# Four constant adds per tile from VectorE to GpSimd, and the two first factors of a low-rank layer applied in turn

## What was changed

Four adds of a constant or of a residual leave VectorE for GpSimd, for each of the two tiles: `f1_lnb` and `f2_b2` to the residual, `s_bo` to `xl`, and `xl` to the residual ahead of the last experts. Each starts once the normalised tile that reads its operand is there, and signals `added` or is waited for through it; GpSimd has 8 more steps. The 128x512 product of U1 and V1 is gone, with its copy, and its weight columns (f2_v1 has 128 columns instead of 512). Instead each tile multiplies its tokens by U1, repeated four times over the 128 output rows, copies the result, and multiplies 32 rows of it by 32 rows of V1, for each quarter of the hidden features, into four different banks. All ORDER strings are new, and FILLS has 81 products instead of 65 at other places.

```diff
@@ -44,7 +44,7 @@
 ...
            ("l2_wk", P), ("l2_bk", 1), ("l2_wv", P), ("l2_wq", P), ("l2_last", 1),
-           ("f2_u1", P), ("f2_v1", F), ("f2_u2", F), ("f2_v2", P), ("f2_b1", FC),
+           ("f2_u1", P), ("f2_v1", P), ("f2_u2", F), ("f2_v2", P), ("f2_b1", FC),
            ("l3_gl", 1), ("l3_bl", 1), ("l3_gate", 1),
@@ -71,21 +71,22 @@
 ...
 ORDER = {
 ...
-    "pool": ("BBAABAABBAABABABBABAB"),
+    "pool": ("BBAABAAABBBAABABAABBBAABAABBB"),
 }
 
-FILLS = [("A", 0, 0, 7), ("A", 0, 1, 5), ("A", 0, 2, 1), ("A", 0, 3, 6), ("A", 2, 2, 1),
-         ("A", 2, 3, 1), ("A", 3, 0, 1), ("A", 4, 1, 1), ("A", 4, 2, 1), ("A", 5, 0, 1),
-         ("A", 5, 1, 1), ("A", 6, 10, 1), ("A", 6, 9, 1), ("A", 7, 0, 5), ("A", 7, 9, 5),
-         ("A", 8, 0, 5), ("B", 5, 0, 2), ("B", 5, 3, 4), ("B", 9, 0, 1), ("B", 9, 1, 1),
-         ("B", 9, 2, 3), ("B", 9, 3, 1), ("B", 11, 0, 3), ("B", 11, 4, 2), ("B", 11, 5, 1),
-         ("B", 11, 8, 2), ("B", 12, 0, 2)]
+FILLS = [("A", 0, 0, 5), ("A", 0, 1, 1), ("A", 0, 2, 3), ("A", 0, 3, 8), ("A", 2, 2, 1),
+         ("A", 2, 3, 1), ("A", 2, 4, 4), ("A", 2, 5, 2), ("A", 3, 0, 2), ("A", 5, 0, 2),
+         ("A", 5, 3, 2), ("A", 5, 1, 3), ("A", 6, 0, 1), ("A", 6, 8, 1), ("A", 7, 0, 3),
+         ("A", 7, 2, 1), ("A", 7, 4, 3), ("A", 7, 9, 7), ("A", 8, 0, 1), ("B", 4, 19, 1),
+         ("B", 5, 0, 1), ("B", 5, 2, 3), ("B", 5, 4, 1), ("B", 9, 0, 2), ("B", 9, 2, 5),
+         ("B", 9, 3, 2), ("B", 10, 3, 1), ("B", 11, 0, 4), ("B", 11, 4, 5), ("B", 11, 9, 1),
+         ("B", 12, 4, 4)]
 
@@ -138,7 +139,7 @@
 ...
 
-        uv1, uv2, v3c = f0_w[:, 0:F], f0_w[:, F:2 * F], f0_w[:, 2 * F:2 * F + T * H3 * D3]
+        uv2, v3c = f0_w[:, F:2 * F], f0_w[:, 2 * F:2 * F + T * H3 * D3]
 
@@ -163,7 +164,7 @@
 ...
         hT = ebuf
-        lrh = pT
+        lrh, lrp = pT, [b[:, 1024:1024 + P] for b in pT]
         cw, cwT = each("cw", [P, P]), each("cwT", [P, P])
@@ -216,6 +217,7 @@
 ...
                                                                 ("var_ready", "rstd_ready", "xn_ready", "xnT_psum", "xnT_ready")]
+        added, xl_ready = [[sem(f"{n}{t}") for t in range(T)] for n in ("added", "xl_ready")]
         post_var, post_rstd = [[sem(f"{n}{t}") for t in range(T)] for n in ("post_var", "post_rstd")]
@@ -252,8 +254,8 @@
 ...
 
-                ch.link(dve.tensor_scalar(tok(xl, t), tok(x_res, t), mv[:, t, 0:1], rstd1[:, t:t + 1],
-                                          ALU.subtract, ALU.mult))
+                dve.tensor_scalar(tok(xl, t), tok(x_res, t), mv[:, t, 0:1], rstd1[:, t:t + 1],
+                                  ALU.subtract, ALU.mult).then_inc(xl_ready[t], 1)
 
@@ -300,8 +302,11 @@
 ...
                     keep_busy(pe, b[3], times)
-                elif isinstance(s, (OneHead, LowRank)):
+                elif isinstance(s, OneHead):
                     keep_busy(pe, b[3], times)
+                elif isinstance(s, LowRank):
+                    assert i != 2
+                    keep_busy(pe, b[2], times)
                 elif isinstance(s, Experts):
@@ -452,7 +457,6 @@
 ...
                     ins.then_inc(v2_psum, 1)
-                    pe.matmul(b2[:, :], W("f2_u1"), W("f2_v1"), start=True, stop=True).then_inc(uv_psum, 1)
                     pe.matmul(b3[:, 0:P], W("s_bv"), W("s_wo"), start=True, stop=True).then_inc(bo_psum, 1)
@@ -470,8 +474,6 @@
 ...
                     act.activation(k2T[:, :], b0[:, 0:NK], ACT.Identity, bias=W("l2_bk")).then_inc(k2_ready, 1)
-                    act.wait_ge(uv_psum, 1)
-                    act.copy(uv1[:, :], b2[:, :]).then_inc(uv_ready, 1)
                 elif i == 1:
@@ -490,10 +492,10 @@
 ...
                 else:
-                    dve.wait_ge(uv_psum, 2)
+                    dve.wait_ge(uv_psum, 1)
                     dve.tensor_copy(uv2[:, :], b1[:, :]).then_inc(uv_ready, 1)
                     dve.wait_ge(S2.a_ready, 2)
-                    dve.wait_ge(uv_ready, 2)
+                    dve.wait_ge(uv_ready, 1)
                     dve.sem_inc(s.side.free, 1)
@@ -558,7 +560,7 @@
 ...
                         "act": (0, 1, 19) + (tuple(range(2, E + 1)) if s.wide else (3,)), "dve": (0, 1, 30) + tuple(range(2, n)) + (31,) if M is M1 else tuple(range(n)),
-                        "pool": ((1, n - 1, 31) if M is M1 else (n - 1,) if M is M0 else ())}
+                        "pool": ((0, 1, n - 1, 31) if M is M1 else (n - 1,) if M is M0 else (0,))}
                 s.hb = (0, E, E * (1 + FC))[M.k]
@@ -674,6 +676,8 @@
 ...
                     dve.wait_ge(cw_ready[t], s.M.k + 1)
+                    if s.M is M3:
+                        dve.wait_ge(added[t], 4)
                 if e:
@@ -695,6 +699,7 @@
 ...
                 if i == 31:
+                    dve.wait_ge(added[t], 1)
                     ch.after()
@@ -703,13 +708,6 @@
 ...
                     s.route(dve, ch)
-                    if M is M3:
-
-                        ch.link(dve.tensor_tensor(s.into, s.into, tok(xl, t), ALU.add))
-                    if M is M1:
-
-                        dve.wait_ge(in_third, 16)
-                        ch.link(dve.tensor_tensor(tok(x_res, t), tok(x_res, t), W("f1_lnb"), ALU.add))
                     return
@@ -785,6 +783,14 @@
 ...
                 M, t = s.M, s.t
+                if i == 0:
+
+                    pool.wait_ge(xn_ready[t], M.n + 1)
+                    if M is M1:
+                        pool.wait_ge(in_third, 16)
+                    pool.tensor_tensor(tok(x_res, t), tok(x_res, t), W("f1_lnb") if M is M1 else tok(xl, t),
+                                       ALU.add).then_inc(added[t], 1)
+                    return
                 if i == 1 and M is M1:
@@ -965,6 +971,8 @@
 ...
                     into = tok(xl if A is LS else x_res, t)
+                    if A is LS:
+                        dve.wait_ge(added[t], 3)
                     ch.after()
@@ -1014,6 +1022,12 @@
 ...
             def pool(s, pool, order, i):
+                if i == 10:
+
+                    pool.wait_ge(xl_ready[s.t], 1)
+                    pool.wait_ge(bo_ready, 1)
+                    pool.tensor_tensor(tok(xl, s.t), tok(xl, s.t), W("s_bo"), ALU.add).then_inc(added[s.t], 1)
+                    return
                 norm_pool(pool, order, s.A.n + 1, s.t)
@@ -1269,7 +1283,7 @@
 ...
         class HeadsLS(Heads):
-            on = {"pe": (0, 1, 2, 4, 5, 7, 6, 9), "act": (0, 1, 10, 2, 3, 4, 5), "dve": (0, 1, 10, 2, 3, 5, 6, 7, 9), "pool": (9,)}
+            on = {"pe": (0, 1, 2, 4, 5, 7, 6, 9), "act": (0, 1, 10, 2, 3, 4, 5), "dve": (0, 1, 2, 3, 5, 6, 7, 9), "pool": (10, 9)}
 
@@ -1320,11 +1334,6 @@
 ...
 
-                if part:
-                    dve.wait_ge(bo_ready, 1)
-                    ch.after()
-                    ch.link(dve.tensor_tensor(tok(xl, s.t), tok(xl, s.t), W("s_bo"), ALU.add))
-                    return
                 dve.wait_ge(LS.k_psum[s.t], LS.k)
@@ -1353,27 +1362,37 @@
 ...
         class LowRank(Stage):
-            on = {"pe": (0, 1, 2), "act": (0, 1), "dve": (0, 1, 2), "pool": (2,)}
+            on = {"pe": (0, 3, 1, 2), "act": (0, 3, 1), "dve": (0, 2), "pool": (0, 2)}
 
 ...
                 s.side, s.before, s.t = side, side.enter(), t
-                s.bn, s.h, s.o = side.b[0], bank[side.b[1]], bank[side.b[2]][:, 0:P]
+                s.bn, s.o, s.low = side.b[0], bank[side.b[0]][:, P:2 * P], bank[side.b[3]][:, P:2 * P]
+
+            def h(s, c):
+
+                return bank[s.side.b[c]][:, 0:P]
 
 ...
                     norm_pe(pe, 5, t, s.bn)
+                elif i == 3:
+                    pe.wait_ge(xnT_ready[t], 6)
+                    pe.wait_ge(in_rest, 16)
+                    pe.matmul(s.low, W("f2_u1"), tok(xnT, t), start=True, stop=True).then_inc(lr_h_psum[t], 1)
                 elif i == 1:
-                    pe.wait_ge(xnT_ready[t], 6)
-                    pe.wait_ge(uv_ready, 2)
+
+                    pe.wait_ge(lr_h_ready[t], 1)
                     for c in range(FC):
-                        ins = pe.matmul(s.h[:, c * P:(c + 1) * P], uv1[:, c * P:(c + 1) * P], tok(xnT, t), start=True, stop=True)
+                        r = slice(c * RANK, (c + 1) * RANK)
+                        ins = pe.matmul(s.h(c), W("f2_v1")[r, :], lrp[t][r, :], start=True, stop=True)
                     ins.then_inc(lr_h_psum[t], 1)
                 else:
+                    pe.wait_ge(uv_ready, 1)
                     for c in range(FC):
-                        pe.wait_ge(lr_h_ready[t], c + 1)
+                        pe.wait_ge(lr_h_ready[t], c + 2)
                         ins = pe.matmul(s.o, lrh[s.t][:, c * P:(c + 1) * P], uv2[:, c * P:(c + 1) * P],
@@ -1381,28 +1400,32 @@
 ...
                     norm_act(act, 5, s.t, s.bn)
+                elif i == 3:
+                    act.wait_ge(lr_h_psum[s.t], 1)
+                    act.copy(lrp[s.t], s.low).then_inc(lr_h_ready[s.t], 1)
                 elif i == 1:
-                    act.wait_ge(lr_h_psum[s.t], 1)
```

(29 more changed lines are left out.)

## The computation

```python
# layer 1, feed-forward: mixture of 8 experts, the two best; a norm behind it
y = layernorm(moe(h), ln_w, ln_b)          # x = x + y   (ln_b is a constant add: f1_lnb)
# layer 2, feed-forward: low rank
h = gelu_tanh(h @ U1 @ V1 + b1)            # U1: 128x32, V1: 32x512
y = h @ U2 @ V2 + b2                       # U2: 512x32, V2: 32x128; x = x + y  (b2: f2_b2)
# layer 3, feed-forward: a transformer block on h = layernorm(x)
a = h + attention(layernorm(h)) @ wo + bo  # 16 heads of 8     (bo: s_bo, with bv @ wo in it)
y = a + experts(layernorm(a))              # 8 experts, best one; x = x + y
```

## Where the time went without the edit

| what | value |
|---|---|
| time, median of 3 runs | 189.64 us (187.31 to 196.76) |
| the profiled execution's own time | 188.37 us |
| its span, slowest core (core 0) | 186.6 us |
| spans and mean granted clocks of the others | 181.9 us at 1.000 (core 3) to 185.9 us at 0.972 (core 6) |
| PE (TensorE matmul) busy | 165.5 us, 89%, 1364 instructions |
| DVE (VectorE) busy | 102.7 us, 55%, 315 instructions |
| ACT (ScalarE) busy | 107.7 us, 58%, 349 instructions |
| POOL (GpSimd) busy | 17.0 us, 9%, 36 instructions |
| chain that ended last | PE 57%, ACT 15%, DVE 14%, DMA 6%, issue 3%, POOL 2% |

### One profiled run, no edit

How to read it: one execution, slowest core, us unless ns; L and a number is a source line. 1 busy time by engine, 2 the same in 40 slices (tenths; PEclk the granted TensorE clock), 3 DMA queues, 4 the chain that set the end, 5 groups by cost and what they waited for, 6 DMA issues and landing times.

```text
span 186.6 us, 3722 instructions; the slowest of 8 cores (181.9 to 186.6 us)
## 1 busy us (share of the span) xinstructions
PE 165.5 (89%) x1364; PEld 146.4 (78%) x1364; DVE 102.7 (55%) x315; ACT 107.7 (58%) x349; POOL 17.0 (9%) x36
## 2 busy tenths in 40 slices
PE   7866999789799999999988997998679689999993
PEld 7856768567689899999856776696466589999992
DVE  4457446899965637225465547996823725410222
ACT  2112474443767548456738499754593895595650
POOL 1325000110010101002022100011020100100000
PEclk9998899999999999999999999999966999999999
DMA  4899999999400000000000000000000000000000
GB/s 129 233 259 342 352 335 322 345 346 351 190 0 4 0 4 2 0 0 4 0 0 4 0 2 0 4 2 0 4 0 0 0 5 0 0 4 0 4 0 28
DMA packets 2985, 15.26 MB, mean 82 GB/s; under 512 B 459, under 2 KB 1560, under 8 KB 2072
## 3 DMA queue, kind: packets, MB, share of 16 engines
q1 hardware_dynamic: 2392, 14.63, 24.0%
q10 hardware_dynamic: 576, 0.40, 0.8%
HBM read 14.89 MB, written 0.13 MB: 81 GB/s over the span
## 4 chain that ended last, share of the span: by engine, by line
PE 57%; ACT 15%; DVE 14%; DMA 6%; issue 3%; POOL 2%; ACTq 1%; DVEq 0%
PE psum L595 16%; PE psum L600 15%; ACT ebuf L935 7%; DMA mask_i<-in_mask 6%; PE psum L873 3%; DVE x_res L681 3%; PE psum L1204 2%; PE psum L891 2%; PE psum L908 2%; ACT ebuf L666 2%; PE psum L1086 2%; PE psum L1068 2%; PE psum L1286 1%; DVE mx L991 1%; DVE ebuf L999 1%
## 5 line engine op out<-in xcount | busy, mean ns | idle before, releaser
L666 ACT ACTIVATE ebuf<-psum,small 128x128 f32<-128x128 f32 x144 | 40.0, 379 | 19.4 <-PE psum L595 19.4
L600 PE MATMUL psum<-f_w,ebuf 128*128 128x128 f32 x288 | 37.5, 277 | 0.1
L595 PE MATMUL psum<-xnT,f_w 128*128 128x128 f32 x288 | 37.1, 277 | 0.0
L600 PEld LDWEIGHTS psum<-f_w,ebuf 128*128 128x128 f32 x288 | 34.7, 192 | 1.2 <-ACT ebuf L666 0.8
L595 PEld LDWEIGHTS psum<-xnT,f_w 128*128 128x128 f32 x288 | 34.4, 192 | 0.0
L288 PE MATMUL psum<-warm 128*128 128x128 f32 x142 | 24.2, 311 | 1.5 <-DVE warm L1475 1.2
L288 PEld LDWEIGHTS psum<-warm 128*128 128x128 f32 x142 | 21.4, 221 | 3.6 <-issue 1.3
L681 DVE SCALAR_TENSOR_TENSOR x_res<-psum,cw,x_res 128x128 f32<-128x128 f32 x32 | 10.9, 349 | 18.3 <-PE psum L600 17.9
L935 ACT ACTIVATE ebuf<-psum,mx 128x128 f32<-128x128 f32 (+1 forms) x48 | 17.9, 412 | 4.4 <-DVE mx L993 4.2
L263 POOL TENSOR_TENSOR rstd<-ve,mhalf 128x1 f32<-128x1 f32 x18 | 11.1, 617 | 85.2 <-DVE ve L247 75.6
L873 PE MATMUL psum<-small,ebuf 128*77 128x128 f32 (+1 forms) x64 | 9.6, 297 | 4.3 <-ACT ebuf L935 4.0
(11 more groups left out here) (200 smaller groups left out, 257.5 us busy)
## 6 DMA issues: line engine op xcount, KB each, us to landing
f_w<-in_f SPq DMA_DIRECT2D x4, 2048.0 KB, 30.4
l_w<-in_l SPq DMA_DIRECT2D x4, 512.0 KB, 13.7
small<-in_small SPq DMA_DIRECT2D x1, 1437.5 KB, 28.8
f_w<-in_f SPq DMA_DIRECT2D x1, 1024.0 KB, 9.1
l_w<-in_l SPq DMA_DIRECT2D x1, 1024.0 KB, 30.0
small<-in_third SPq DMA_DIRECT2D x1, 212.0 KB, 14.9
small<-in_first ACTq DMA_DIRECT2D x1, 205.5 KB, 3.4
out_x<-x_res SPq DMA_DIRECT2D x2, 64.0 KB, 1.6
```

What stands on the lines that cost most here:

```text
L595: ins = pe.matmul(s.hidden(k), s.w1(k // M.fc, k % M.fc), tok(xnT, s.t), start=True, stop=True)
L600: ins = pe.matmul(s.y_at(e), s.h_at(e, c), s.w2(e, c), start=(c == 0), stop=(c == s.M.fc - 1))
L666: act.activation(s.h_at(k // M.fc, k % M.fc), s.hidden(k), M.func, bias=W(M.b1)[:, k:k + 1]).then_inc(hT_ready[t], 1)
```

## Forecast, written ahead of the run

TensorE busy without a gap from 60 to 90 us, then chains of short dependent steps on all engines to 152 us. 189.6 - 1.0 (edits and order) - 1.9 (clock) is 186.7 us, range 183.5 to 190.3.

## Measured

The kernel now needs 1.0% less time.

The changed kernel takes 185.62 us (median of 4 runs, 185.4 to 185.81) against 188.73 us for the kernel before. The ratio is 0.9896 with a 95% interval of 0.9866 to 0.9926, about 2.0 us off; it puts the kernel before at about 187.6 us. In some runs of either kernel one die or both show a lower granted clock and the time is longer: such runs are left out of the ratios and of the time with the swap and the outputs undone, and on the chip of the first four experiments, where nearly all runs were such (0.91 to 0.95 from 60 to 90 us on one die), the cores of the other die, called the better die, are compared. Run again on another chip the changed kernel took 185.38 against 186.92 us, ratio 0.9916 (0.9891 to 0.994).

A forecast was written before the change was run, and what follows sets the result against it.

The forecast's parts named there:

- the clock was to give 1.9 us: Granted clock kept whole by denser warm work, chance one in two, worth up to 4.7 us: -1.9 us on average.
- the rest 1.0: All terms without the clock: -0.86 -0.29 +0.3 +0.4, about -0.5 us, and another -0.5 for the new order.
- The product of the two first factors goes: 0.86 us, all of it gained: The 128x512 product leaves the stretch in which TensorE has no gap: 0.86 us, all gained.
- The new low-rank steps come to near zero in the chain: Low-rank stage: 0.64 us of TensorE goes per tile; a product, a ScalarE copy and two handoffs come; counted as 0.
- The 0.91 us taken for the four full products: Low-rank stage: each of four full products taken as 0.91 us, to become four row quarters estimated at 0.27 us.
- The constant adds cost 0.3 us in all on GpSimd and give 0.29 us on VectorE: One of eight adds is in the chain, 0.29 us gained; GpSimd adds of 0.5 to 0.6 us cost 0.3 in all.
- Sixteen more warm products delay by 0.4 us; the order gives 0.5 us: Sixteen extra products, 3.5 us of TensorE mostly in waits, allowed 0.4 us of delay; the new order given -0.5 us.
- The denser warm work before and in the last attention may keep the clock whole, one chance in two: Last attention: whole clock, one chance in two, worth up to the 4.7 us between cores, -1.9 us on average.
- The 4.7 us between core 0 and a whole-clock core: Core 0, granted 0.62 from 138 to 145 us, ends 4.7 us after core 3; taken as the most the clock gives.
- the 0.27 us worked out from the four products of 512 columns in 1.08 us: Low-rank stage: four 32-row products estimated at 0.27 us for 128 columns, from 1.08 us at 512 columns.

The follow-up runs named there:

- the first four experiments: Old fills in the changed kernel 190.16 us, new fills in the kernel before 190.45; changed kernel with adds back 188.46, with old low-rank layer 188.88; kernel before 190.53.

## Review

### Why the prediction was right, and which of its steps were not

The prediction was 186.7 us, 183.5 to 190.3, most likely within 2%. Measured were 185.62 us, a ratio of 0.9896, inside the range and within 2%. It was forecast as 2.9 us off 189.6 us, of which the clock was to give 1.9 us and the rest 1.0. By the ratio the kernel before is nearer 187.6 us, and 2.0 us went. So the starting time was about 2 us too high and the gain about 0.9 us too large; that these two errors partly offset each other in the 186.7 us is luck. The main cause of the gain is not in the two edits that name the change. It is the new order of the steps together with the new list of fills: they keep TensorE busier in two attention stages, and there the granted clock no longer falls from 2.4 GHz to the lower level of 1.2 GHz (0.50 of full speed in a 1 us stretch of such a fall). On the second chip 54 of 120 cores of the kernel before had a mean granted clock of at most 0.985, and 1 of 56 of the changed kernel. On the first chip it was 5 of 8 cores of the one profiled execution before and 5 of 32 in the four runs of the changed kernel; the two of them that were profiled had lost their clock between 10 and 32 us. On the second chip the median slowest core went from 185.1 to 183.4 us, 1.7 us, while the cores whose clock stayed whole went only from 181.9 to 181.2 us, 0.7 us. About 1.0 us is clock.

The two named edits do not explain the 0.7 us either: in the medians whole-clock cores ended 0.1 us later with the low-rank layer put back and 0.2 us later with the adds put back. Two whole-clock cores, one of each kernel, show where the 0.7 us arise. The changed kernel is 0.78 us ahead when the experts of layer 1 are done and 0.30 us behind at the norm ahead of the last attention (121.97 against 121.67 us). It is 0.46 us ahead at the scores, 0.27 us ahead at the last add, and the other 0.43 us lie in how the outputs are sent.

**"The product of the two first factors goes: 0.86 us, all of it gained."** Half right. With the old low-rank layer put back, and the product with it, the norm behind the experts of layer 1 began 0.97 us later, as forecast. "All of it gained" failed: 0.38 us of it reached the last attention on the cores compared, and at the end it was 0.4 us on these cores and 0.1 us in the medians of whole-clock cores, which are of two chips. The slowest core of the better die, the one whose clock was not lowered, ended at 183.1 us with the old low-rank layer and at 183.1 us with the old adds, so the product cannot be seen there.

**"The new low-rank steps come to near zero in the chain."** Wrong, and this is where most of the 0.86 us went. The 0.91 us taken for the four full products is the row of the layer's second product, which stays; the first took 1.05 us. The four row quarters are quick: eight instructions in 0.50 us, half of that. But the Gelu table load stands behind the new copy in ScalarE's list. From the copy of the turned tile to the end of that table load ScalarE needs 0.99 plus 1.28 us with the old layer and 1.29 plus 1.28 us with the new one, and the exponentials behind it wait for the same engine. So 0.30 us of the time taken from TensorE was given back on ScalarE in the later tile. The first tile's low-rank stage, from the transpose to the residual add, gave back 0.37 us more: 4.48 us against 4.11. Of a lead of 1.05 us at the table load behind the experts of layer 1 this leaves the 0.38 us.

**"The constant adds cost 0.3 us in all on GpSimd and give 0.29 us on VectorE."** Both terms measure as about nothing. An add took 0.41 to 0.46 us on GpSimd, not 0.5 to 0.6, and with all eight back on VectorE the time was 1.1% under the kernel before, where the changed kernel was 1.0 and 0.8% under it on two other chips, and whole-clock cores ended at 181.4 us against 181.2. The Trainium skill says in "GPSIMD Engine Reference", § 4.1 Engine selection, that a two-input elementwise operation is about twice as slow there as on VectorE. Here 0.41 to 0.46 us stand against 0.28 us, 1.5 to 1.6 times, which is less.

**"Sixteen more warm products delay by 0.4 us; the order gives 0.5 us."** The delay was not there: the new fills in the old kernel moved whole-clock cores from 181.9 to 182.0 us. The order's part was about right: one swap in TensorE's list alone gave 0.5 us on whole-clock cores, as the scores of the last attention no longer wait behind the other tile's weighted sums. Besides, tile B now ends last, so the first output is issued at 178.12 us, where before both were issued from 179.50 us on. Undoing both in the changed kernel made whole-clock cores 2.6 us later, much more than the 0.9 us of the two together: in the new lists of ScalarE and VectorE the copies that the weighted sums need come late, and the scores behind these sums began at 129.28 us, not 127.13.

**"The denser warm work before and in the last attention may keep the clock whole, one chance in two."** The whole clock came, but the size and the reason were wrong. The 4.7 us between core 0 and a whole-clock core are two falls: core 0 was 2.5 us behind already at 62 us and at the last scores (130.07 against 127.59 us), from a fall between 10 and 22 us, granted 0.86, which is in both kernels. Only the other 2.2 us belong to the last attention, and of the median slowest core the clock gave about 1.0 us, not 1.9.

Warm products did not do it in the last attention. There TensorE waits for the exponentials of ScalarE. On whole-clock cores this wait was 1.89 us in the kernel before and 1.89 us with the new fills in the old order, since the new products stand behind it; of the 8 us from 130 to 138 us TensorE was busy 4.72 and 4.89 us, and three of eight and two of eight cores fell. With the one swap alone in the old kernel the wait was 1.00 us, TensorE was busy 5.71 us and none of eight fell. With the whole new order it was 1.22 us and 5.74 us, and with the old fills in that order 0.99 us and 5.70 us; none fell in either. With the swap undone in the new order it was 1.89 us again, and four of eight fell. Real work moved there: the half of the other tile's weighted sums that stood ahead of the scores stands behind them now, where it fills part of the wait.

The fills counted elsewhere, in the attention of layer 1, where the prediction saw no fall at all because it had read core 0 and core 3 only: cores 2 and 5 were granted 0.72 from 48 to 54 us. On the cores that fell there with the old fills TensorE had been busy 5.5 to 5.8 of the 7 us from 41 to 48 us, with the new fills it was 6.2 to 7.0. But the busy time of a stretch does not say which core falls: with the old fills cores at 5.55 us both fell and did not, and three cores of the kernel before had 6.1 to 6.4 us and kept their clock.

Each place has its own cure, over nine profiled executions. With the old order 9 of 24 cores fell between 130 and 145 us, with the new one, or its one swap, 0 of 48. With the old fills 9 of 24 cores fell between 41 and 54 us, with the new ones 0 of 48. Either half alone (the new order with the old fills, the new fills with the old order) left 12 or 13 of the 24 cores of the better die with a mean clock of at most 0.985, and their slowest core at 185.1 and 185.2 us, where the kernel before had 184.4; with both halves, and the adds or the low-rank layer as before, it was 183.1 us. This fits a time that is set by the slowest core, for which one place is enough. What isn't settled is whether other differences between the lists share in it, and why a core falls where its neighbour with the same work does not; the fall at 10 to 22 us (0.86) is in both kernels, and nothing was tried there.

The Trainium skill, in "TensorE: Matmul & The Clock Gate", § Part 1, tells of two levels of the clock, 1.2 and 2.4 GHz, which follow what TensorE did before. The traces agree: on core 0 of the kernel before the same two instructions (L1276) took 0.22 us at 128.59 us and 0.43 us at 139.54 us, where the granted clock was 0.50 of full speed.

### What to carry to other kernels

Where cores show different granted clocks for one program, separate the time first: the span of the cores whose clock stayed whole tells of the chain, the share of cores that fell tells of the rest, and the slowest core mixes both. Look at every core, stretch by stretch, since each place can fall on its own; here curing one of two places left the slowest core where it was or nearly so. Real work moved behind the start of a long wait served twice here: whole-clock cores ended 0.5 us earlier, and no core fell in that stretch, where useless products that stood behind the wait had changed nothing. An edit that shortens a busy engine is to be followed through the next stage, where another engine's list may take the gain back.

### What the runs showed of the hardware that was not expected

Whether a core falls differs between the cores of one execution that runs the same program: in the kernel before 3 of 8 fell from 130 to 145 us and 2 of 8 from 48 to 54 us, and core 3 in neither place, though TensorE was busy 5.55 of the 7 us from 41 to 48 us on core 3 as on core 5, which fell. Putting back two places of the order in the changed kernel, a swap in TensorE's list and the order of the outputs, made it 1.4% slower than the kernel before, with 4 of 8 cores falling. What one early fall costs differs between the kernels: core 4 of the kernel before, with its only fall between 10 and 22 us and a mean clock of 0.991, ended at 184.3 us, 2.4 us after core 3. In the changed kernel's second profile cores with a mean clock of 0.991 ended at 181.8 to 182.8 us and those with 0.999 at 181.0 to 181.3 us. Four row-quarter products of 128 columns took 0.50 us for all eight instructions, more than the 0.27 us worked out from the four products of 512 columns in 1.08 us.
